# FP4 rounding units taken from ScalarE as scaled magnitudes, and scaling as a plain product

## The edit

`quant_scaled` takes the place of `quant_head`. The factor TIES_DOWN is multiplied into the small array of inverse scales, and the values are a plain product. The unit is no longer the masked exponent times a constant: ScalarE writes |value| times 2^22 (`size_x`, `size_h`), and DVE raises it to a floor. For hidden tiles the floor (`floor_h`) follows `finish`; for x it follows directly, after a wait for ScalarE. In ScalarE's order `normed` now stands ahead of the second `silu`.

```diff
+UNIT_STEP = 2.0 ** 22
+UNIT_FLOOR = UNIT_STEP * (1.0 + 2.0 ** -21)
...
-def quant_head(nc, dve, src, groups, amax, scale, inv, val, unit):
+def quant_scaled(nc, dve, src, groups, amax, scale, inv, val):
...
-    nc.vector.scalar_tensor_tensor(out=val, in0=src, scalar=TIES_DOWN, in1=inv.unsqueeze(2).to_broadcast([n, groups, BLK]),
-                                   op0=ALU.mult, op1=ALU.mult)
+    nc.vector.tensor_scalar(inv, inv, TIES_DOWN, None, ALU.mult)
     dve.drain()
-    nc.vector.tensor_scalar(unit.bitcast(I32), val.bitcast(I32), EXPONENT, None, ALU.bitwise_and)
-    dve.drain()
-    return nc.vector.tensor_scalar(unit, unit, 1.0, ROUND_HALF, ALU.max, ALU.mult)
+    return nc.vector.tensor_tensor(val, src, inv.unsqueeze(2).to_broadcast([n, groups, BLK]), ALU.mult)
...
+                def size_x(n):
+                    act.wait_ge(x_scaled, n + 1)
+                    nc.scalar.activation(x_unit[:], x_val[:], ACT.Abs, scale=UNIT_STEP).then_inc(x_sized, 1)
+
+                def size_h(m, q):
+                    act.wait_ge(scaled, m + 1)
+                    nc.scalar.activation(h_unit[:, q], h_val[:, q], ACT.Abs, scale=UNIT_STEP).then_inc(sized, 1)
...
                 def step(n, i, p):
                     if has(2 * n, NT):
                         hidden_turned(2 * n)
+                    if has(2 * n + 2, NT):
+                        size_h(2 * n + 2, 0)
                     if has(2 * n + 3, NT):
                         silu(2 * n + 3, 1)
                     if has(n + 2, B):
                         turned(n + 2, p)
                     if has(2 * n + 1, NT):
                         hidden_turned(2 * n + 1)
+                    if has(2 * n + 3, NT):
+                        size_h(2 * n + 3, 1)
+                    if has(n + 3, B):
+                        normed(n + 3, 1 - p)
                     if has(2 * n + 4, NT):
                         silu(2 * n + 4, 0)
                     if has(n + 3, B):
-                        normed(n + 3, 1 - p)
+                        size_x(n + 3)
...
-                    quant_head(nc, dve, groups(xn[:, p]), GX, x_amax[:], x_scale[:], x_inv[:], x_val[:], x_unit[:])
+                    quant_scaled(nc, dve, groups(xn[:, p]), GX, x_amax[:], x_scale[:], x_inv[:], x_val[:]).then_inc(x_scaled, 1)
+                    dve.wait_ge(x_sized, n + 1)
+                    nc.vector.tensor_scalar(x_unit[:], x_unit[:], UNIT_FLOOR, None, ALU.max)
                     dve.drain()
                     nc.vector.tensor_tensor(x_tmp[:], x_val[:], x_unit[:], ALU.add).then_inc(x_stretched, 1)
...
-                    quant_head(nc, dve, hgroups(h[:]), GH, h_amax[:], h_scale[:, q], h_inv[:], h_val[:, q],
-                               h_unit[:, q]).then_inc(stretched, 1)
+                    quant_scaled(nc, dve, hgroups(h[:]), GH, h_amax[:], h_scale[:, q], h_inv[:], h_val[:, q]).then_inc(scaled, 1)
+
+                def floor_h(m, q):
+                    dve.wait_ge(sized, m + 1)
+                    nc.vector.tensor_scalar(h_unit[:, q], h_unit[:, q], UNIT_FLOOR, None, ALU.max).then_inc(stretched, 1)
...
                     if has(2 * n - 1, NT):
                         finish(2 * n - 1)
+                    if has(2 * n + 2, NT):
+                        floor_h(2 * n + 2, 0)
...
                     if has(2 * n, NT):
                         finish(2 * n)
+                    if has(2 * n + 3, NT):
+                        floor_h(2 * n + 3, 1)
```

More of the change, by code:

```diff
@@ L594, in stage_mix_ffn @@
             sem("b_" + n) for n in ("mix_done", "x1", "var", "rstd", "shift", "xn", "stretched", "xq", "xt_done", "qT"))
+        x_scaled, x_sized, scaled, sized = sem("b_scaled"), sem("b_sized"), sem("f_scaled"), sem("f_sized")
         (gate_done, h_done, silu_done, h_free, stretched, hq_ready, t_done, t_out, d_done, x2_ready) = (
```

## The computation

```python
def fp4_quant_dequant(x):
    xb = x.reshape(shape[:-1] + (shape[-1] // BLOCK, BLOCK))
    scale = jnp.max(jnp.abs(xb), axis=-1, keepdims=True) / 6.0
    scale = jnp.maximum(scale, jnp.float32(1e-12))
    xn = xb / scale
    idx = jnp.searchsorted(_MID, jnp.abs(xn))
    q = _GRID[idx] * jnp.sign(xn) * scale
    return q.reshape(shape)

def fp4_linear(x, w):
    return jnp.einsum('bsk,nk->bsn', fp4_quant_dequant(x), fp4_quant_dequant(w))
```

## Baseline

| What | Before |
|---|---|
| time, median of 3 runs | 1550.24 us (1549.15 to 1550.62) |
| the profiled execution's own time | 1548.7 us |
| its span | 1547.1 us |
| mean granted TensorE clock | 0.872 |
| busy in the span: PE / DVE / ACT / POOL | 80% / 55% / 27% / 36% |
| the stage that is changed | first rounding unit of x at 206.2 us, last `finish` at 551.9 us |
| one entry in steady state (starts of `finish` at 452.62 and 473.13 us) | 20.5 us |

### Profiler output for the unedited kernel

One profiled execution on the slowest core, in us unless ns is written; L12 is line 12 of the kernel. 1 busy time (PEld: TensorE's weight loads), 2 busy tenths in 40 slices (PEclk: granted clock), 3 DMA queues, 4 the chain that ended last, 5 costly groups with the idle time before them and its releaser, 6 DMA issues. The chain is left out here.

```text
span 1547.1 us, 24683 instructions
## 1 busy us (share of the span) xinstructions
PE 1231.8 (80%) x6742; PEld 866.8 (56%) x6743; DVE 857.2 (55%) x2025; ACT 421.4 (27%) x725; POOL 550.1 (36%) x501
## 2 busy tenths in 40 slices
PE   5995169999999835877887788788838999999970
PEld 4883046666666622544554455454837777777750
DVE  3766648888888734555565555544466222222217
ACT  1330022222222120433343344334200322332320
POOL 0212326666666643342234223300001444444430
PEclk8997589999999965998899899989555999999995
DMA  4442111111110023444334344431200112121219
GB/s 138 159 158 90 42 42 40 41 41 41 41 41 0 1 76 89 130 100 122 111 109 125 92 112 135 102 110 31 95 14 14 58 62 64 61 64 61 61 47 323
DMA packets 103223, 125.38 MB, mean 81 GB/s; under 512 B 10529, under 2 KB 88226, under 8 KB 103186
## 3 DMA queue, kind: packets, MB, share of 16 engines
q1 hardware_dynamic: 84370, 85.86, 19.8%
q0 software_dynamic: 9216, 26.23, 5.3%
q10 hardware_dynamic: 9600, 12.85, 2.7%
HBM read 86.72 MB, written 38.17 MB: 81 GB/s over the span
## 5 line engine op out<-in xcount | busy, mean ns | idle before, releaser
L1208 DVE TENSOR_REDUCE c_negmax<-c_ps_s 128x2 f32<-128x512 f32 x256 | 166.4, 687 | 141.6 <-PE c_ps_s L1299 140.2
L1170 ACT ACTIVATE c_probs<-c_ps_t 128x1024 f32<-128x1024 f32 x128 | 130.9, 1023 | 277.0 <-PE c_ps_t L1313 277.0
L1297 PE MATMUL c_ps_s<-c_kst,c_qst 96*128 96x256 bf16 x512 | 112.7, 316 | 93.3 <-DMA c_kst<-k_parts 91.8
L1818 PE MATMUL e_ps_h<-w,e_xT 128*128 x576 | 184.5, 464 | 1.5 <-ACT e_xT L1738 1.5
L856 PE MATMUL f_ps_h<-guT,b_qT 128*128 128x352 f32 x512 | 164.2, 476 | 3.8 <-ACT b_qT L703 3.7
L1326 PE MATMUL c_ps_o<-c_probs,c_va 128*32 128x256 f32 x1024 | 137.9, 389 | 1.9
L1818 PEld LDWEIGHTS e_ps_h<-w,e_xT 128*128 128x128 f32 x576 | 104.7, 192 | 49.0 <-issue 3.9
L856 PEld LDWEIGHTS f_ps_h<-guT,b_qT 128*128 128x128 f32 x512 | 97.9, 196 | 58.6 <-issue 10.4
L1712 POOL DMA_INDIRECT e_x<-x3n,e_idx x72 | 70.0, 973 | 168.1 <-DVE e_idx L1778 163.3
L1297 PEld LDWEIGHTS c_ps_s<-c_kst,c_qst 96*128 96x128 bf16 x512 | 44.5, 107 | 133.0 <-issue 91.5
L1311 PE MATMUL c_ps_t<-c_qst,c_kst 99*128 99x256 bf16 x512 | 108.0, 307 | 9.3 <-DMA c_qst<-m_rows 7.5
(11 more groups left out here) (288 smaller groups left out, 2181.9 us busy)
## 6 DMA issues: line engine op xcount, KB each, us to landing
o_y<-expert_out SPq DMA_DIRECT2D x32, 256.0 KB, 4.6
q_parts<-c_qT SPq DMA_DIRECT2D x16, 384.0 KB, 2.7
k_parts<-c_kT SPq DMA_DIRECT2D x16, 384.0 KB, 3.2
c_qst<-q_parts SPq DMA_DIRECT2D x32, 192.0 KB
c_kst<-k_parts SPq DMA_DIRECT2D x32, 192.0 KB
w<-in_L_ffn_w_dram ACTq DMA_DIRECT2D x8, 704.0 KB, 4.4
a_x<-in_x_dram SPq DMA_DIRECT2D x16, 256.0 KB, 2.9
a_ctx<-in_ctx_dram SPq DMA_DIRECT2D x16, 256.0 KB, 3.2
```

Of the source, the lines that this page charges most:

```text
L1170: nc.scalar.activation(probs[:, g % 2], ps_t[:].rearrange("p h (t s) -> p h t s", t=TT), ACT.Exp).then_inc(exp_done, 1)
L1208: nc.vector.tensor_reduce(negmax[:, h], ps_s[:, j].rearrange("p (t s) -> p t s", t=TT), X, ALU.max, negate=True).then_inc(max_done, 1)
L1297: nc.tensor.matmul(ps_s[:, j, t * S:(t + 1) * S], qst[0:KS, p, h, t * P:(t + 1) * P], kst[0:KS, p, h], start=(t == 0), stop=False, skip_gr ...
L1818: m = nc.tensor.matmul(ps_h[:, p, q, 0:EF], xT[:, p, c], w1[:, bass.ds(off + (c * 2 * EF + q * EF), EF)], start=(c == 0), stop=(c == CH - 1))
```

## Timing with the edit

New time over old: 1.0077, so slower.

| What | Before | After |
|---|---|---|
| time, median of 5 runs each | 1549.15 us (1543.47 to 1550.62) | 1560.84 us (1558.19 to 1564.05) |
| ratio, with its 95% interval | | 1.0077 (1.006 to 1.0095) |
| span of the profiled execution | 1547.1 us | 1556.5 us |
| changed stage, first addition of x's unit to last `finish` | 206.7 to 551.9: 345.2 us | 207.9 to 563.1: 355.2 us |
| one entry, mean of five in steady state | 102.40 / 5 = 20.48 us | 105.88 / 5 = 21.18 us |

The account below looks back on a forecast made before the run. VectorE was taken to set the pace of the stage, TensorE close behind. Per entry -0.9 + 0.8 + about 2.0 = +1.9 us, over some 14 full entries +26 us, gave 1576 us, range 1545 to 1600.

Parts of the forecast that it names:

- VectorE sets the pace and TensorE leaves little to win: In the stage from about 206 to 554 us: VectorE busy 26.55 of 30 us, TensorE 28.78 close behind.
- The removal of the exponent masks less the small products where these wait for nothing: On VectorE, masks of 0.53 us per hidden tile go, small products of about 0.25 come: about 0.9 us gained per entry.
- The wait for ScalarE: In quant_x, VectorE waits idle for ScalarE's activation of 0.60 us, with two handovers about 0.8 us.
- about 2.0 of new collisions: After finish, GpSimd's three settle operations start about 2 us later and delay VectorE: about +2.0 us per entry.
- Scale, inverse product and scaling of x: In quant_x, each waits up to 1.4 us more for the odd tile's settle operations, some 5.0 us.
- The even tile's settle: GpSimd's settle operations of the even tile fall upon the next quant_h: up to 1.3 us more.
- The rival: Products start in GpSimd's gaps, earlier finish spares TensorE's wait: entry falls 0.4 us, time near 1544 us; faster 0.15.

## Review

### Why the prediction was right in direction and wrong in size

The main cause of the slowdown is the "plain product". It is no cheaper than the fused one (0.89 us alone, both, on a hidden tile), and it needs one more VectorE operation, the small product on the inverse scales, which with its gap costs 0.26 us, three times an entry. Put alone into the kernel before, the split took 1564.15 us against 1547.94; with the fused product put back into the changed kernel it took 1551.28 us, 1.0027 of before instead of 1.0077. The rest of the change nearly cancels itself: the hidden unit's last operation moved behind `finish`, alone, costs 1.91 us per entry (1567.77 us against 1546.2); with ScalarE's units on top of it an entry is only 0.26 us longer than before; the split makes that 0.70.

Four kernels that all take x's unit from ScalarE show the two parts crossed, in us per entry (before: 20.48):

| hidden tiles' unit | fused product | split product |
|---|---|---|
| as before, ahead of `finish` | 20.67 | 21.37 |
| from ScalarE, floor behind `finish` | 20.74 | 21.18 |

The split costs 0.70 or 0.44 us; the other move adds 0.07 or gives back 0.19. The 0.44 is less because, with the floor behind `finish`, VectorE waits for GpSimd's rstd (one over the standard deviation), and with the split it waits 0.37 us less.

Point by point:

- That VectorE sets the pace and TensorE leaves little to win held. The entry's growth follows VectorE's account to 0.06 us.
- The removal of the exponent masks less the small products where these wait for nothing, forecast at -0.9 us per entry, held: 1.72 us of masks went, and the split adds some 0.8 us (0.77 where it stood alone). But summed into a net gain, the term hid that the small products decide the outcome.
- The wait for ScalarE, forecast at +0.8, was 0.70 us idle, less 0.08 of a gap saved. The duration was right, its weight was not: with x's mask back on VectorE in the changed kernel the time was 1564.62 us, 1.0127 of before and not lower, since mask and scale then wait for GpSimd instead, 0.97 us more per entry. Alone in the kernel before, ScalarE's unit for x cost 0.19 us per entry.
- The step that failed is "about 2.0 of new collisions", the waits that VectorE was to meet because GpSimd's three rounding operations on a hidden tile (settle) start later. New waits there were: 0.84 us in the products (their growth of 1.64 less the small products where these wait for nothing), 0.40 in the floor of x, 0.60 for GpSimd's late rstd, together 1.84. But the same move takes GpSimd's first settle operation off `finish`: its copy of two numbers fell from 547 to 169 ns, twice an entry, and some drain gaps went, 0.92 us in all. The forecast counted what the moved operations run into and not what they leave. The net was +0.9 and not +2.0, so the entry grew by 0.70 and not by 1.9 us, and the time by 11.7 and not by 26 us.
- The places were off as well, so that the 1.84 came near 2.0 is luck. Scale, inverse product and scaling of x were each to wait up to 1.4 us more. Only the small product did (1.31 us, 0.18 free). The plain product began 0.03 us ahead of GpSimd's operation and took 0.69 us, less than the fused one's 1.54. The even tile's settle was to cost the next tile up to 1.3 us; its small product took 0.71 us instead of 0.19. The late rstd was not foreseen: GpSimd's own operation for it grew from 0.71 to 1.24 us behind VectorE's product.
- The rival, that the products would start in GpSimd's gaps and make it faster, came true for that one product only.

What was not settled is why the total with the split alone rose by some 4 us beyond its entries. In its profile the stage began 6.3 us later than before, ahead of any changed operation, but whether the other executions share that start was not seen. ScalarE's new order, with `normed` ahead of the second `silu`, was not tested by itself; it belongs to the rest of the change, which without the split costs 0.26 us per entry. Of the four kernels in the table the one at 20.67 us keeps the old order.

### What to carry to other kernels

Before splitting a fused operation of the engine that sets the pace, look whether the simpler operation is shorter at all. Here it was not (0.89 us both), and the added one was lost whole with its gap, 0.26 us each time, behind GpSimd or free. When an operation that starts another engine's work is moved, tally both what that work now runs beside and what it used to run beside. Before an exchange is called costly for its wait, look what else would wait at that place.

### What the runs showed of the hardware

Several kinds of operation on VectorE, and GpSimd's, waited in these runs until the other engine's operation had ended, whoever came second, and the profile counts that wait as busy time. A floor on x took 0.43 us free and 0.83 beside GpSimd, the small product on x 0.18 and 1.31, a two-element copy 0.17 and 0.55; the other way round, GpSimd's scaling went from 1.39 to 1.90 us when VectorE's product began 0.03 us earlier. VectorE's group maximum took 886 ns in every kernel, beside GpSimd or not, and its operations that read PSUM kept theirs (0.68 us for the addition beside GpSimd). The Trainium skill, on its page "SBUF — State Buffer" under "Who interferes with whom", says that the two engines share one pair of ports as an exclusive lock, that "Issue order, not op shape, decides who blocks", and that a reduction never takes part. The traces agree: with VectorE's product on x first, 0.69 and 1.90 us; with GpSimd's operation running first, 1.54 for VectorE's product (fused, 0.69 alone) and 1.39; 886 ns for the reduction throughout.

Not expected was that an operation which has waited ends sooner than its own length after the release, by 0.14 or 0.15 us each time. The fused product on x ended 0.54 us after GpSimd and takes 0.69 alone; the floor on x ended 0.29 us after it and takes 0.43; the small product 0.04 and 0.18. So the split lost the same behind GpSimd as free: the plain product ended 0.80 us after GpSimd's operation where the fused one ended 0.54 after it, 0.26 us later, and free the small product and its gap put it 0.26 us back as well.
